# Gram products moved within SBUF, a shared tower laid out by features, and twelve picked tables instead of thirteen

## The diff under test

One medium table fewer is picked, so it is gathered (56 gathers instead of 52) and the pass of the two medium tables has one table. The ids are loaded by a DMA that GpSimd issues first instead of one at the head of SyncE's list. The Gram entries go from SBUF to SBUF, for each tile in eight blocks of columns (f > g, with zero rows in the weights for the entries that a block has too many), and layer 1 contracts 128 rows in place of 117. The portions are 256, 128 and 128 samples. Layer 2 has its features on partitions, so its bias and ReLU are one operation per half, on ScalarE and VectorE, and layer 3 is a matmul. TensorE's order is changed around these, and the ten filler matmuls near the end are gone.

```diff
-KEEP_WARM = 10
-PICKED_MEDIUM = 2
+PICKED_MEDIUM = 1
+COLUMN_BLOCKS = ((0, 4), (4, 4), (8, 4), (12, 4), (16, 4), (20, 2), (22, 2), (24, 2))
+CHUNK_BLOCKS = ((1, 4), (2, 3), (0, 5, 6, 7))
...
+def block_rows(n_features, b):
+    first, width = COLUMN_BLOCKS[b]
+    return (n_features - 1 - first) * width
...
-    portions = [(t, 0, P) for t in range(TILES)]
+    portions = [slice(0, 2 * P), slice(2 * P, 3 * P), slice(3 * P, B)]
...
+        def move_block(engine, t, b):
+            first, width = COLUMN_BLOCKS[b]
+            c, row = block_place(NF, b)
+            engine.dma_start(pairs[row:row + block_rows(NF, b), c, t * P:(t + 1) * P],
+                             gram[QUAD * t + first + 1:QUAD * t + NF, first:first + width, :]).then_inc(pairs_moved[t][c], 16)
...
-            sp.dma_start(ids_sb[:], ids).then_inc(ids_loaded, 16)
...
-            for m in range(TILES - 1):
-                sp.wait_ge(gram_copied_act, BLOCKS * (m + 1))
-                sp.wait_ge(gram_copied_dve, BLOCKS * (m + 1))
-                write_first_rows(sp, m)
-                write_other_rows(sp, m)
-                write_turned_columns(sp, m)
-                for c in range(KC):
-                    read_pairs(sp, m, c)
+            for t in range(TILES):
+                sp.wait_ge(gram_copied_act, BLOCKS * (t + 1))
+                sp.wait_ge(gram_copied_dve, BLOCKS * (t + 1))
+                for b in (1, 4, 2, 3, 0, 5, 6, 7) if t < TILES - 1 else (1, 4, 0, 6):
+                    move_block(sp, t, b)
...
+            pool.dma_start(ids_sb[:], ids).then_inc(ids_loaded, 16)
...
+            def layer2(m, products=range(N2)):
...
+                for k in range(N1):
...
+                    for n in products:
+                        last = nc.tensor.matmul(h2_products(m, n), w2_sb[:, k, n * P:(n + 1) * P], h1[m][:, k, :],
+                                                start=k == 0, stop=k == N1 - 1)
...
+            def layer3(m):
...
+                for n in range(N2):
+                    pe.wait_ge(h2_made[n], m + 1)
+                    last = nc.tensor.matmul(y_ps[m], w3_sb[:, n:n + 1], h2[m][:, n, :], start=n == 0, stop=n == N2 - 1)
...
-            for _ in range(KEEP_WARM):
-                nc.tensor.matmul(transposed_ps[0][:, 0, :], identity[:], identity[:], start=True, stop=True)
+            layer1_dense(LAST)
+            layer3(0)
+            layer3(1)
             for c in range(KC):
-                layer1_pairs(LAST_PORTION, c)
-            layer2(LAST_PORTION)
-            turn_y(LAST_PORTION)
+                layer1_pairs(LAST, c)
+            layer2(LAST)
+            layer3(LAST)
...
-            write_turned_columns(nc.scalar, 3)
-            relu1(2)
-            read_pairs(nc.scalar, 3, 2)
-            relu1(3)
+            for b in (2, 3, 5, 7):
+                move_block(nc.scalar, TILES - 1, b)
+            relu1(1)
+            relu2(1)
```

More of the change, by code:

```diff
@@ L34, with block_place, dlrm_tower @@
 ACT_RING = 2
-def dlrm_tower(nc, dense, ids, pick_ids, pick_tables, tables, w_pairs, w_dense, b1, w2, b2, w3, out):
+COLUMN_BLOCKS = ((0, 4), (4, 4), (8, 4), (12, 4), (16, 4), (20, 2), (22, 2), (24, 2))
[3 more added lines that the diff above has]
+    return (n_features - 1 - first) * width
+def block_place(n_features, b):
+    for c, members in enumerate(CHUNK_BLOCKS):
+        if b in members:
+            return c, sum(block_rows(n_features, other) for other in members[:members.index(b)])
+def dlrm_tower(nc, dense, ids, pick_ids, pick_tables, tables, w_pairs, w_dense, columns, w2, out):
     D, B = dense.shape
@@ L41, in dlrm_tower @@
     NF = NG + 1 + NP
-    ND = (NF - 1) // 2
     KP, KC, H1 = w_pairs.shape
-    FC = NF // KC
-    NW = FC + ND - 1
     H2 = w2.shape[1]
@@ L52, in dlrm_tower @@
     FIRST_PICK = NG + 1
-    assert D == P and B == 512 and NF == 27 and KP == FC * ND and TILES == 4 and N1 == 4 and N2 == 2 and NQ == 4
+    assert D == P and B == 512 and NF == 27 and KP == P and KC == len(CHUNK_BLOCKS) and TILES == 4 and N1 == 4 and N2 == 2 and NQ == 4
     MEDIUM = range(SINGLES + 2, SINGLES + 2 + PICKED_MEDIUM)
@@ L84, in dlrm_tower, with width_of, tiles_of @@
     assert pick_tables.shape[0] == sum(table_rows(NP - 1))
-    portions = [(t, 0, P) for t in range(TILES)]
+    portions = [slice(0, 2 * P), slice(2 * P, 3 * P), slice(3 * P, B)]
     PORTIONS = len(portions)
-    LAST_PORTION = PORTIONS - 1
-    PR = NF + ND
-    gram_dram = [nc.dram_tensor(f"gram_dram{t}", (NF, PR, P), F32, kind="Internal").ap() for t in range(TILES)]
+    LAST = PORTIONS - 1
+    def width_of(m):
+        return portions[m].stop - portions[m].start
+    def tiles_of(m):
+        return range(portions[m].start // P, portions[m].stop // P)
     with ExitStack() as ctx:
@@ L122, in dlrm_tower @@
         gram = sb("gram", [P, NF, P])
-        pairs = [sb(f"pairs{t}", [KP, KC, P]) for t in range(TILES)]
+        pairs = sb("pairs", [P, KC, B])
         w_pairs_sb = sb("w_pairs_sb", [KP, KC, H1])
@@ L126, in dlrm_tower, with tower @@
         w2_sb = sb("w2_sb", [P, N1, H2])
[L127 to L136, removed]
+        columns_sb = sb("columns_sb", [P, N1 + 2 * N2])
+        b1_sb = columns_sb[:, 0:N1]
+        b2_sb = columns_sb[:, N1:N1 + N2]
+        w3_sb = columns_sb[:, N1 + N2:N1 + 2 * N2]
+        def tower(buffer, first, n, width):
+            return table[buffer][:].rearrange("p c d -> p (c d)")[:, first:first + n * width].rearrange("p (n s) -> p n s", s=width)
+        h1 = [tower(0, 0, N1, 2 * P), tower(1, 0, N1, P), tower(1, N1 * P, N1, P)]
+        h2 = [tower(2, 0, N2, 2 * P), tower(0, 2 * N1 * P, N2, P), tower(1, 2 * N1 * P, N2, P)]
+        y_row = tower(2, 2 * N2 * P, 1, B)[0:1, 0, :]
         transposed_ps = [psum(f"transposed_ps{i}", [P, T_PER_BANK, P]) for i in range(T_BANKS)]
@@ L140, in dlrm_tower, with h2_products, reader, read_by @@
         picked_ps = [psum(f"picked_ps{i}", [P, 2, B]) for i in range(2)]
[L141 to L148, removed]
+        y_ps = [transposed_ps[1 - m // LAST][:].rearrange("p n s -> p (n s)")[0:1, portions[m]] for m in range(PORTIONS)]
         def h1_products(m, n):
+            if m == LAST:
+                bank = (gram_ps[0], gram_ps[1], picked_ps[PASSES % 2][:, 0, :], picked_ps[PASSES % 2][:, 1, :])[n]
+                return bank[:, 0:P]
             half, i = divmod(n, NH)
[L153 to L157, removed]
+            width = width_of(m)
+            return picked_ps[PASSES % 2][:, half, i * width:(i + 1) * width]
+        def h2_products(m, n):
+            return picked_ps[1 - PASSES % 2][:, n, 0:width_of(m)]
+        def reader(m, n):
+            return (n % 2, n // 2) if m == LAST else divmod(n, NH)
+        def read_by(m, half):
+            return [n for n in range(N1) if reader(m, n)[0] == half]
         table_loaded = [sem(f"table_loaded{i}") for i in range(RAW)]
@@ L185, in dlrm_tower @@
         gram_copied_dve = sem("gram_copied_dve")
-        first_rows_written = [sem(f"first_rows_written{m}") for m in range(PORTIONS)]
-        other_rows_written = [sem(f"other_rows_written{m}") for m in range(PORTIONS)]
-        pairs_read = [[sem(f"pairs_read{m}_{c}") for c in range(KC)] for m in range(PORTIONS)]
+        pairs_moved = [[sem(f"pairs_moved{t}_{c}") for c in range(KC)] for t in range(TILES)]
         layer1_done = [sem(f"layer1_done{half}") for half in range(2)]
-        layer2_done = sem("layer2_done")
+        layer2_done = [sem(f"layer2_done{n}") for n in range(2)]
         h1_made_act = sem("h1_made_act")
         h1_made_dve = sem("h1_made_dve")
-        h2_shifted_made = sem("h2_shifted_made")
-        y_made = sem("y_made")
-        y_turned = sem("y_turned")
+        h2_made = [sem("h2_made_act"), sem("h2_made_dve")]
+        layer3_done = sem("layer3_done")
         y_copied = sem("y_copied")
         out_written = sem("out_written")
-        tower_loaded = sem("tower_loaded")
         N_WEIGHT_DMAS = 4
@@ L294, in _ @@
             sp.dma_start(w2_sb[:], w2.rearrange("(c p) n -> p c n", p=P)).then_inc(weights_loaded, 16)
[L295 to L299, removed]
-            for m in range(TILES - 1):
-                sp.wait_ge(gram_copied_act, BLOCKS * (m + 1))
-                sp.wait_ge(gram_copied_dve, BLOCKS * (m + 1))
-                write_first_rows(sp, m)
-                write_other_rows(sp, m)
-                write_turned_columns(sp, m)
-                for c in range(KC):
-                    read_pairs(sp, m, c)
[L309 to L317, removed]
+            sp.dma_start(columns_sb[:], columns).then_inc(weights_loaded, 16)
+            for t in range(TILES):
[3 more added lines that the diff above has]
+                    move_block(sp, t, b)
             sp.wait_ge(y_copied, 2)
@@ L420, in layer1_dense @@
             def layer1_dense(m):
-                t, first, width = portions[m]
                 if m == 0:
@@ L427, in layer1_dense @@
                     pe.wait_ge(picked_copied, PASSES - 1)
-                if m == 2:
```

(201 more changed lines are left out.)

## The program it belongs to

```
e = stack([tbl_f[ids[:, f]] for f in range(26)], axis=1)      # 512 x 26 x 128
combined = concatenate([dense[:, None, :], e], axis=1)        # 27 features
interactions = einsum('bfd,bgd->bfg', combined, combined)
z = concatenate([dense, interactions[:, iu, ju]], axis=1)     # 351 pairs, f < g
h = concatenate([z, dense], axis=1)                           # 607
h = maximum(h @ W_top1 + b_top1, 0)                           # 512
h = maximum(h @ W_top2 + b_top2, 0)                           # 256
y = h @ W_top3                                                # 1
```

## The kernel as it stood

| | |
|---|---|
| median time | 113.3 us |
| profiled execution: time, span | 114.19 us, 112.3 us |
| TensorE matmuls busy | 101.8 us (91%) |
| VectorE / ScalarE / GpSimd busy | 72.0 / 56.9 / 63.3 us |
| chain that ended last | PE 75%, DVE 15%, issue 5%, DMA 3% |
| picking matmuls (L351) in that chain | 36% of the span |
| gathers (L338) | 52, 62.5 us busy |
| granted TensorE clock | full in all 40 slices |

### Profiler output for the unedited kernel

How to read it: one execution, slowest core, us unless ns; L and a number is a source line. 1 busy time by engine, 2 the same in 40 slices (tenths; PEclk the granted TensorE clock), 3 DMA queues, 4 the chain that set the end, 5 groups by cost and what they waited for, 6 DMA issues and landing times.

```text
span 112.3 us, 3586 instructions
## 1 busy us (share of the span) xinstructions
PE 101.8 (91%) x1560; PEld 87.7 (78%) x1560; DVE 72.0 (64%) x131; ACT 56.9 (51%) x82; POOL 63.3 (56%) x60
## 2 busy tenths in 40 slices
PE   4999996999999999999999999799999697497980
PEld 4986774888888888999989898698789586486950
DVE  0399999999999998599928453374474643122032
ACT  5396689999487793897907305032332033110030
POOL 3379879787777777778777776777630000000000
PEclk9999999999999999999999999999999999999999
DMA  2996999987755959999313254355325110331000
GB/s 60 313 387 127 289 349 354 339 318 232 302 206 206 315 188 282 371 264 272 105 51 73 50 121 123 95 102 137 101 73 108 37 49 6 57 91 43 0 0 1
DMA packets 8167, 18.52 MB, mean 165 GB/s; under 512 B 1798, under 2 KB 3970, under 8 KB 8044
## 3 DMA queue, kind: packets, MB, share of 16 engines
q1 hardware_dynamic: 6192, 14.48, 41.1%
q0 software_dynamic: 1664, 3.41, 10.8%
q10 hardware_dynamic: 296, 0.41, 1.5%
HBM read 16.93 MB, written 1.36 MB: 163 GB/s over the span
## 4 chain that ended last, share of the span: by engine, by line
PE 75%; DVE 15%; issue 5%; DMA 3%; ACT 0%; DVEq 0%
PE picked_ps L351 36%; PE gram_ps L415 11%; PE picked_ps L450 8%; DVE onehot_dve L596 8%; PE picked_ps L467 7%; PE transposed_ps L399 5%; DVE table_lo L601 4%; DMA wanted<-pick_ids 3%; PE picked_ps L438 3%; PE gram_ps L450 2%; PE transposed_ps L579 2%; DVE feat L614 1%; PE gram_ps L438 1%; DVE table L640 1%; DVE table L643 1%
## 5 line engine op out<-in xcount | busy, mean ns | idle before, releaser
L338 POOL DMA_INDIRECT rows<-tbl,ids_sb x52 | 62.5, 1201 | 18.3 <-issue 15.2
L351 PE MATMUL picked_ps<-onehot_dve,table_hi 128*128 128x512 f32 (+1 forms) x123 | 40.7, 355 | 0.9 <-DVE onehot_dve L596 0.9
L351 PE MATMUL picked_ps<-onehot_dve,table_lo 128*128 128x512 f32 (+1 forms) x123 | 39.1, 343 | 0.0
L596 DVE TENSOR_SCALAR onehot_dve<-wanted,row_small 128x512 fp32r<-128x512 int32 (+1 forms) x63 | 30.3, 541 | 6.6 <-DMA wanted<-pick_ids 4.7
L351 PEld LDWEIGHTS picked_ps<-onehot_dve,table_hi 128*128 128x128 f32 x123 | 23.3, 190 | 5.0 <-issue 1.8
L351 PEld LDWEIGHTS picked_ps<-onehot_dve,table_lo 128*128 128x128 f32 x123 | 23.2, 188 | 2.9
L744 ACT COPY gram<-gram_ps 27x432 f32<-27x432 f32 x16 | 8.1, 508 | 25.0 <-PE gram_ps L415 24.9
L620 DVE COPY gram<-gram_ps 27x432 f32<-27x432 f32 x16 | 9.7, 608 | 10.9 <-PE gram_ps L415 10.8
L601 DVE TENSOR_TENSOR table_lo<-table,table_hi 128x1024 fp32r<-128x1024 f32 (+2 forms) x14 | 16.1, 1174 | 0.3 <-ACT table_hi L695 0.3
L695 ACT CAST table_hi<-table 128x1024 fp32r<-128x1024 f32 (+1 forms) x12 | 12.8, 1086 | 6.6 <-PE picked_ps L351 4.4
L415 PE MATMUL gram_ps<-feat 128*27 128x27 f32 x1024 | 13.4, 193 | 2.7 <-issue 1.5
(11 more groups left out here) (42 smaller groups left out, 73.9 us busy)
## 6 DMA issues: line engine op xcount, KB each, us to landing
table<-pick_tables SPq DMA_DIRECT2D x10, 512.0 KB, 5.9
wanted<-pick_ids SPq DMA_DIRECT2D x5, 512.0 KB, 5.9
table<-pick_tables SPq DMA_DIRECT2D x2, 640.0 KB, 6.7
rows<-tbl,ids_sb POOLq DMA_INDIRECT x52, 5.8
w_pairs_sb<-w_pairs SPq DMA_DIRECT2D x1, 702.0 KB
pairs<-gram_dram SPq DMA_DIRECT2D x11, 58.5 KB
gram_dram<-gram SPq DMA_DIRECT2D x4, 153.0 KB
table<-pick_tables SPq DMA_DIRECT2D x2, 256.0 KB, 4.2
```

The source lines that it names most:

```text
L338: pool.indirect_dma_start(rows[t % (TILES - 1)][:, f, :], None, tables[f], bass.IndirectOffsetOnAxis(ap=ids_sb[:, t * NG + f:t * NG + f + ...
L351: last = nc.tensor.matmul(picked_ps[p % 2][:, a, 0:width], part[g % 2][:, a * n + c, :], onehot[:, a, 0:width], start=c == 0 and part is t ...
L596: dve.tensor_scalar(onehot_dve[m % DVE_RING][:, 0:n, 0:width], wanted[i][:, 0:n, samples], row_numbers(g)[:, c:c + 1], None, ALU.is_equal) ...
```

## A guess before measuring

Gathering was to replace TensorE as the limit, with features near 90.3 us; Gram work to 94.9, the hop to 99.4 and a 7.2 us tail end the span near 106.6 us. Predicted time: 107.6 us, between 104.8 and 111.3 us.

## On the chip

The kernel now needs 7.7% more time.

The changed kernel takes 122.81 us (median of 10 runs, 121.11 to 125.98) against 113.78 us (median of 10 runs, 112.96 to 117.36): 1.077 times the time, 95% interval 1.070 to 1.084. By the medians it is slower by 9.0 us; the ratio and its interval compare the faster executions of each kernel alone. Single executions of it spread by 4%.

A forecast was written before the change was run, and what follows sets the result against it.

The forecast's parts named there:

- one hop of 4.5 us in place of 8.5 us: After the last Gram copies: a move inside SBUF, four transfers on each of two queues, replaces DRAM write, read back and fillers.
- Gathering takes over from TensorE: Before the last tile's features: four more gathers, about 5.0 us, end at 86.6 us; features complete near 90.3 against 89.83 us.
- 4.7 us of picking: TensorE's pass of the medium tables: one table fewer halves a pass of 9.33 us, saving about 4.7 us.
- The ids come 0.7 us earlier: At the gathers' start: ids no longer queue behind other loads on SyncE, perhaps 0.7 us less.
- The last tile's Gram products and copies in 4.6 us: After the last tile's features: 4.6 us instead of 6.1, part of which was waiting for the previous tile's pairs; ends at 94.9.
- The tail of 7.2 us: Behind the hop: 7.2 us instead of 7.8; layers 1 and 2 keep their times, the weighing becomes one short activation.
- The rival: Way to no gain: gathers land near 93 us, eight transfers issue in 7 us; about 113 us; chance within 2%: 0.10.
- the chances: For the whole kernel's time: 0.86 for faster by over 2%, 0.10 within 2%, 0.04 for slower by over 2%.
- the forecast gain of 5.7 us: Whole kernel: the span ends near 106.6 instead of 112.3 us, so the time falls by 5.7 us.

## Looking back

### Why the prediction was wrong

**What happened, in one sentence.** The change makes the kernel 9.0 us slower (113.78 to 122.81 us) mainly because ScalarE, which now issues four of the last tile's transfers, needs 4.05 us for the issues (103.00 to 107.05 us) and does the activation that layer 2 waits for only behind them: with that one activation moved ahead of the issues the kernel took 117.26 us, 5.5 us less.

**The step that failed: one hop of 4.5 us in place of 8.5 us, and nothing else between the Gram copies and the tail.** The prediction counted the eight transfers as a delay until the data land. It did not follow what stands behind them in ScalarE's program: two activations of the portion before. TensorE waited 6.0 us for the first, its clock fell to half in that wait, and layer 2 of this portion then took 3.62 us instead of the 2.3 us of the run with the activation ahead. TensorE came to the last pairs at 113.51 us, 10.6 us after the Gram copies ended at 102.92. The hop itself was sized nearly right: by the trace the last of these transfers landed at 108.16 us, 5.2 us after the copies, so the pairs lay ready for 5 us before TensorE came to them. With the activation ahead it was 5.2 us as well (102.08 to 107.28), and TensorE's first use of the pairs at 107.20 us had waited for the second activation, not for the transfers.

**Gathering takes over from TensorE, and the last features are complete at 90.3 us: wrong, though the gathers ended as forecast.** They ended at 86.47 us (forecast 86.6), and the last landed at 88.15 us, 1.7 us later (forecast 3). But TensorE came to the last tile's transposes only at 94.84 us, and the features were complete at 96.51. The prediction took for granted that TensorE, spared 4.7 us of picking, would be there in time. By the end of the picking it had kept 1.35 us of them: the first layer 1 products start at 66.05 instead of 67.40 us, after a start 1.2 us later and 1.0 us of waiting for a gather at 46 us; the rest of the difference is not traced. Then it fell behind in the third tile's Gram products. The kernel before weaves these between wider work and spends 3.5 us on them; the changed one runs all 256 in a row, after a wait of 1.9 us and beside the second tile's transfers, and takes 7.9 us. With these transfers held back the same products took 4.2 us, but layer 1 then waited 3.29 us for its pairs and no gain was left. With the products split around layer 1's and the activation ahead, the kernel took 115.21 us, 2.1 us less than with the activation ahead alone.

**The ids come 0.7 us earlier: the sign was wrong.** The prediction had them queue behind other loads on SyncE, but before they were the first load that SyncE issued, at 0.74 us; GpSimd issues its load at 1.28 us. GpSimd's load took 5.16 us from issue to landing, SyncE's 3.3 us. Ahead of GpSimd's other work, the load also pushed the identity matrix back, for which TensorE's first products wait (2.91 instead of 1.62 us). The first gather started at 6.70 instead of 4.31 us. With that load alone put back on SyncE the kernel took 120.66 us, 2.1 us less. The Trainium skill, "DMA: Bandwidth & Descriptors", Specifications, puts the first byte at about 1 us for transfers that GpSimd describes in software and 0.6 us for those of SyncE and ScalarE. From issue to landing the traces here agree on which is later, and the difference, 1.9 us, is larger.

**The last tile's Gram products and copies in 4.6 us: 6.4 us.** They run from 96.56 to 102.92 us. The prediction took part of the 6.1 us of before for a wait for the pairs of the tile before, which would go with the DRAM read. It is no such wait: before, TensorE stood still for 0.96 us after 7 of the second half's 128 products, a place where the program waits for nothing, and in the changed kernel it stands still for 1.32 us after 38 of them. In the traces of both kernels and of the six experiments such a wait (0.54 to 1.32 us) ends 1.33 to 1.48 us after the end of a 16 KB packet of the instruction queue. That suggests that TensorE's own instructions come late there; no run tests it.

**The tail of 7.2 us was nearly right.** From the last pairs' first use at 113.51 us it is 7.5 us to the end of the span at 121.0.

**The clock.** It was a likely culprit, since it falls to 1.2 GHz just where the third tile's products run. With the wait ahead of them filled, it stayed at 2.4 GHz until 82 us, and the products still took 7.3 us; the kernel took 121.88 us. The lower clock is not what makes them slow. Filling the wait gained 0.9 us by the medians, within the spread, and nothing on top of the activation ahead (118.15 against 117.26 us).

**The rival and the chances.** The prediction's way to no gain, about 113 us, asked for gathers that land near 93 us and for eight issues that take 7 us; the last gather landed at 88.15 us, and the two engines issued side by side in 4.05 us. So neither came about. The time of the issues did matter, but through what ScalarE did only behind them, and "slower by over 2%" had been given a chance of 0.04.

The activation, the ids and the split are worth 5.5, 2.1 and 2.1 us by the medians. They were not run all three together, so that they add up to the loss of 9.0 us is only suggested. The fastest of the runs, with the activation ahead and the products split, was still 1.1 us above the kernel before, and none of it says where the forecast gain of 5.7 us would have been found.

### What to carry to other kernels

A transfer issued from ScalarE costs ScalarE's own time, here 0.7 to 1.7 us each: before an issue is placed there, read what stands behind it in that engine's program, and put the work that TensorE waits for first. A saving on TensorE counts only if the order behind it keeps TensorE fed: look at which narrow products lose their wide neighbours, and at which transfers now run beside them. A load at the head of an engine's list does not thereby land first; when each engine issues, and the time from issue to landing, are in the trace.

### What the runs showed of the hardware

The cost of issuing does not go down in proportion to the bytes: ScalarE's four issues of 36, 28, 6 and 2 KB took 1.69, 0.84, 0.75 and 0.68 us.

Small transfers in flight slowed TensorE's narrow products when many ran in a row: 256 products of 27 columns took 7.8 us beside the eight small transfers of a tile and 4.2 us without them, at the lower clock for most of the time in both, and 7.3 us beside them at the full clock. In the kernel before, 64 at a time between wider products and beside DRAM reads, the 256 took 3.5 us. The waits inside are 0.3 to 0.4 us with only four products between some of them. By which resource is open. The Trainium skill, "Runtime: NRT & Kernel Launch", Instruction fetch mechanics, says that instructions arrive by DMA in blocks of 16 KiB and that the cost is mostly hidden. The trace shows such a queue (12 packets, 0.20 MB). The short waits keep no fixed distance to its packets (0.1 to 5.1 us after the last one's end), unlike the single longer wait in the last tile's products (1.33 to 1.48 us), which speaks against late instructions as their cause; no run settles it.
